# One register per packed block, one first-layer batch per quad, and spreads and indices by quads in a graph network on one core

## The chip, the cores and the metric

The kernel runs on one core of one Trainium2 chip. A core has a matrix engine (TensorE, "PE" in the profile, with its weight loads as "PEld"), a vector engine (VectorE, "DVE"), an activation engine (ScalarE, "ACT"), GpSimd ("POOL") and SyncE ("SP"), which here only issues transfers. The metric is the device time of one launch in microseconds, the median of several runs. TensorE runs at 1.2 or 2.4 GHz as the throttle grants it; the profile's PEclk is the granted clock as a share of full speed.

## The reference

Four graph layers follow each other over 12,500 nodes with 128 features and 200,000 edges, sorted by `dst`. After each, the input is added and the rows are normalised. Only the first matters here:

```python
edge_index = jnp.stack([src, dst])
def _L0_gnn_ref(x, edge_index, edge_weight, W, b):
    hidden = jnp.einsum('ni,oi->no', x, W) + b
    dst = edge_index[0]
    src = edge_index[1]
    msgs = edge_weight[:, None] * hidden[src]
    return jax.ops.segment_sum(msgs, dst, num_segments=x.shape[0])
x = _layernorm(x + _L0_gnn_ref(x, edge_index, edge_weight, L0_gnn_W, L0_gnn_b))
```

So in this layer a row of `hidden` is read at the sorted end of each edge, weighed, and added at the other end, which lies anywhere.

## The kernel before, in words

Nodes are numbered anew: those that have edges at the sorted end get ranks in order, the others come behind them. 128 nodes are a block (98 blocks), 128 edges a tile, 4 tiles a quad (512 edges, 391 quads), 4 quads a group (98 groups). Since an average node has 16 edges, a quad touches about 32 ranks.

**The prologue** (`prologue`) finds the ranks and packs the nodes' features by rank into `xTr`, in 14 steps of 7 blocks. In each step VectorE counts, TensorE sums over blocks, VectorE turns this into ranks (`number`, L427) and writes the step's start ranks to `starts_at`. ScalarE waits for them, loads them into registers (`starts_of_step`, L178), and then places each block: TensorE multiplies the block's features with a selection matrix (L312) and the blocks' node ids likewise (L313), ScalarE copies the features to `xTr` at the first register (L338) and the ids to `id_row` at the first (L341) and at the second register (L343), the place among the nodes without edges. Two PSUM banks alternate. Meanwhile SP loads features and begins the four accumulators in memory (`begin_sums`, L240), a burst of transfers per step that it issues when the step before has been multiplied.

**The first edge stage** (`edges_sum0`) uses these engines as a pipeline, each with its own written-out loop over quads (`pipelined`, L87). A stage in it is a function with a lag: at place q it runs for quad q minus its lag. The first two groups (8 quads) are written out, the middle is a hardware loop over pairs of groups, the last pair is written out again.

- SP loads a group's relative ranks `rel`, its digits, weights, sources and first blocks `meta` (L505), for two groups at a time.
- The table `tab` holds the rows of `hidden` by rank in SBUF. It is made in 25 batches of 4 blocks: TensorE multiplies (L548), VectorE adds the bias (L622). Five batches come ahead of the first quad, the other twenty in the second group, five ahead of each of its quads (`batches_of`, L493).
- VectorE makes the selection matrices `spread` of a whole group in two operations of 2048 (`spread_group`, L638), two quads ahead of the group's first (lag -2).
- TensorE loads the quad's four first blocks into registers, multiplies the sources' digits (L567), reads the rows of `tab` through `spread` (16 passes, L574) and, one quad behind, sums edges of a tile that have the same source (L585).
- ScalarE weighs the rows (L601) and copies the sums out (L609).
- VectorE compares sources (L648), masks and counts duplicates (L656, L658) and, once per group, makes the indices at which the sums are added; duplicates go to a trash row (`indices`, L665 to L673).
- GpSimd adds each tile's sums to one of four accumulators in memory, by one indirect transfer per tile, 1564 in all (L531). It waits for the group's indices, the quad's sums and the accumulator's last transfer. `pool_wait` is a wait and a no-op.

Behind this stage lie a node phase, the second layer's edges, and so on; none of them is edited.

Of the kernel before, what the change touches and what calls it, by code (L numbers as in the profile page):

```python
# [86 lines left out]
def pipelined(eng, stages):  # L87
# [16 lines left out]
    with eng.Fori(1, last) as i:  # L104
        for q in range(body):
            quad(i, q)
# [71 lines left out]
def starts_of_step(nc, of, n):  # L178


    nc.engines[mybir.EngineType.Activation].nop(nofuse=True)
    why = "a block's first rank, and where its window among the nodes without edges begins: both count nodes"
    return nc.values_load_multi_w_load_instructions(of[0:1, n * STEP:(n + 1) * STEP, :].rearrange("o b i -> o (b i)"), engines=[mybir.EngineType.Activation], min_val=0, max_val=NP - P, skip_runtime_bounds_check_because=why)[1]


def prologue(nc, a, t, keep, xTr):

    with ExitStack() as ctx:
# [19 lines left out]
        starts_at = m.sb("starts_at", [P, NB, 2], I32)  # L208
# [107 lines left out]
        def _(act):  # L316
# [12 lines left out]
            for n in range(STEPS):  # L329
# [4 lines left out]
                for b in range(n * STEP, (n + 1) * STEP):  # L334
                    full, empty = starts_of[2 * (b % STEP):2 * (b % STEP) + 2]
# [7 lines left out]
                    act.copy(id_row[:, bass.ds(empty, P)], packed_ps[b % 2][0:1, P:2 * P]).then_inc(ids_placed, 1)  # L343
# [16 lines left out]
        def _(v):  # L360
# [66 lines left out]
            def number(n):  # L427
# [9 lines left out]
                v.tensor_copy(starts_at[:, of, 0], first_rank[:, of])  # L437
                v.tensor_tensor(starts_at[:, of, 1], first_rank[:, of], after_empty[:, of], ALU.add).then_inc(starts_made, 1)
# [17 lines left out]
def edges_sum0(nc, a, t, keep, xTr):  # L456

    with ExitStack() as ctx:
# [4 lines left out]
        src, srcf, dup, flag, ix = m.sb("src", [P, 2, TILES], I32), m.sb("srcf", [P, 2, TILES]), m.sb("dup", [P, 2, TILES]), m.sb("flag", [P, TILES]), m.sb("ix", [P, 2, TILES], U32)  # L463
        away = m.sb("away", [P, TILES])
# [18 lines left out]
        BATCHES, BATCHES_FIRST, BATCHES_PER_QUAD = -(-NB // QUAD), 5, 5  # L483
# [9 lines left out]
        def batches_of(n, j):  # L493

            if not isinstance(n, int) or n != 1:
                return range(0)
            lo = BATCHES_FIRST + BATCHES_PER_QUAD * j
            return range(min(BATCHES, lo), min(BATCHES, lo + BATCHES_PER_QUAD))

        @block.sync  # L500
        def _(sp):
# [3 lines left out]
            def load(n, h, k):  # L505
                if any_yet(QUADS * free(n)):
                    sp.wait_ge(weighted_made, QUADS * free(n))
                    sp.wait_ge(ix_made, free(n))
# [29 lines left out]
        def _(pe):  # L538
# [5 lines left out]
            def multiply(i):  # L544
                if i >= 2:
                    pe.wait_ge(tab_made, i if i < BATCHES_FIRST else 1 + i)
# [6 lines left out]
            pe.wait_ge(tab_made, 1 + BATCHES_FIRST)  # L553
# [34 lines left out]
            pipelined(pe, [(spread_quad, 0), (sum_quad, 1)])  # L588
# [25 lines left out]
        def _(v):  # L614
# [12 lines left out]
            def add_biases(n, h, k, j):  # L627
                for i in batches_of(n, j):
                    add_bias(i)
            v.wait_ge(fixed_made, 1)  # L630

            def spread_group(n, h, k):
                v.wait_ge(edges_in[h], landed(k, EDGE_DMAS))
                if any_yet(QUADS * free(n)):
                    v.wait_ge(row_made, QUADS * free(n))
                v.tensor_copy(srcf[:, h, :], src[:, h, :])
                for half in range(2):
                    spread_half = v.tensor_tensor(spread[:, h, half, :], rel[:, h, :], fixed_ps[:, P + half:P + half + 1].broadcast_to([P, GE]), ALU.is_equal)  # L638
                spread_half.then_inc(spread_made, 1)

            def compare(n, h, k, j):
                q = QUADS * n + j
                v.wait_ge(spread_made, made(n))
# [16 lines left out]
            def indices(n, h, k):  # L660
# [1049 lines left out]
```

## Time and profile before

| what | value |
|---|---|
| median of 3 runs | 9870.43 us (9865.9 to 9874.09) |
| the profiled execution's own time | 9865.99 us |
| its span in the profile | 9864.2 us |
| mean granted TensorE clock | 0.826 |
| instructions | 189262 |
| moved by the DMA engines | 1129.14 MB |

The span lies within 2 us of the profiled execution's time, so microseconds of the trace can be set against the run's time as they are. The profiled execution is 4.4 us below the median. Times in rows count from the span's start. An engine's busy time leaves out waits, branches, register work and the issue of transfers.

### The profile page before, as it was taken

How to read it: one execution, taken by the hardware profiler on the slowest of the kernel's cores; microseconds unless marked ns; L12 is line 12 of the kernel's file. 1: busy time of each engine (PE TensorE's matmuls, PEld its weight loads, DVE VectorE, ACT ScalarE, POOL GpSimd, SP SyncE). 2: the span in 40 equal slices, each digit the busy share in tenths (PEclk: the TensorE clock that was granted, in tenths of full speed). 3: DMA queues.
4: the chain of work that ended last, by engine and by line, in shares of the span. 5: the costliest groups of instructions: out<-in, count | busy, mean ns of one | idle time of the engine just before them, and what ended most of it. 6: DMA issues, size and time to landing. Idle time of an engine off the chain costs nothing. (4 is left out here: it accounts for less than half of the span.)

```text
span 9864.2 us, 189262 instructions
## 1 busy us (share of the span) xinstructions
PE 6849.9 (69%) x44907; PEld 5986.6 (61%) x44907; DVE 4868.6 (49%) x10288; ACT 3499.4 (35%) x12056; POOL 7360.2 (75%) x6750
## 2 busy tenths in 40 slices
PE   5655555555544499999999788888888655555554
PEld 3544444444443288888887588888887455555554
DVE  4544444444443633333333677777777533333333
ACT  3222222222221244444444455555555233333333
POOL 4588888888888577777776677777775777777776
PEclk5777777777776799999999998989998877777777
DMA  6344444444444844444444666666665422222222
GB/s 195 45 54 55 54 53 55 54 53 56 53 53 49 248 134 132 135 131 132 134 132 131 182 185 185 185 185 183 185 186 178 148 79 79 82 79 79 82 79 80
DMA packets 1010022, 1129.14 MB, mean 114 GB/s; under 512 B 307273, under 2 KB 748428, under 8 KB 1009615
## 3 DMA queue, kind: packets, MB, share of 16 engines
q0 software_dynamic: 425472, 583.57, 30.3%
q1 hardware_dynamic: 584438, 544.28, 18.4%
q8 instruction: 45, 0.74, 0.0%
q14 instruction: 67, 0.55, 0.0%
HBM read 812.71 MB, written 320.94 MB: 115 GB/s over the span
## 5 line engine op out<-in xcount | busy, mean ns | idle before, releaser
L531 POOL DMA_INDIRECT acc<-edge_sums,edge_ix x1564 | 2412.9, 1543 | 601.8 <-issue 285.3
L985 POOL DMA_INDIRECT edge_rows<-kv,edge_ix x1532 | 1464.7, 956 | 480.8 <-issue 438.7
L985 POOL DMA_INDIRECT edge_rows<-a,edge_ix x1532 | 1445.9, 944 | 478.7 <-issue 451.7
L985 POOL DMA_INDIRECT edge_rows<-types,edge_ix x1532 | 1445.7, 944 | 466.9 <-issue 458.7
L585 PE MATMUL edge_sum_psum<-edge_weighted,edge_equal 128*128 128x128 f32 x3128 | 513.0, 317 | 1337.8 <-ACT edge_weighted L601 1337.8
L585 PEld LDWEIGHTS edge_sum_psum<-edge_weighted,edge_equal 128*128 128x128 f32 x3128 | 466.2, 229 | 1353.2 <-issue 1353.2
L1129 DVE TENSOR_TENSOR edge_spread<-edge_rel,edge_place_psum 128x512 f32<-128x512 bf16 x782 | 502.4, 684 | 1214.3 <-PE edge_msg_psum L1073 1196.4
L574 PE MATMUL edge_row_psum<-edge_tab,edge_spread 128*128 x6256 | 926.1, 309 | 0.0
L574 PEld LDWEIGHTS edge_row_psum<-edge_tab,edge_spread 128*128 128x128 f32 x6256 | 848.7, 218 | 109.2 <-issue 109.2
L1403 PE MATMUL edge_q_psum<-rows_tab,edge_spread 128*128 x6256 | 878.5, 300 | 46.4 <-issue 42.9
L1203 PE MATMUL edge_in_psum<-keep_ident,edge_rows 128*128 128x128 f32 x1564 | 329.6, 347 | 835.9 <-DMA edge_rows<-types,edge_ix 805.4
L1070 PEld LDWEIGHTS edge_msg_psum<-rows_tab,edge_spread 128*128 128x128 f32 x6256 | 769.0, 194 | 190.9 <-issue 190.9
L1275 DVE TENSOR_TENSOR edge_hot<-edge_place_psum,edge_last 128x512 f32<-128x512 f32 x391 | 270.4, 692 | 1207.8 <-PE edge_red_psum L1222 1204.0
L1403 PEld LDWEIGHTS edge_q_psum<-rows_tab,edge_spread 128*128 128x128 f32 x6256 | 828.4, 214 | 62.6 <-issue 62.3
L609 ACT COPY edge_sums<-edge_sum_psum 128x512 f32<-128x512 f32 x391 | 233.3, 597 | 1729.7 <-DMA acc<-edge_sums,edge_ix 1665.4
L1203 PEld LDWEIGHTS edge_in_psum<-keep_ident,edge_rows 128*128 128x128 f32 x1564 | 208.6, 170 | 926.7 <-DMA edge_rows<-types,edge_ix 682.5
L1070 PE MATMUL edge_msg_psum<-rows_tab,edge_spread 128*128 x6256 | 769.5, 277 | 0.0
L601 ACT ACTIVATE edge_weighted<-edge_row_psum,edge_w 128x128 f32<-128x128 f32 x1564 | 452.3, 383 | 552.0 <-PE edge_row_psum L574 531.4
L1222 PE MATMUL edge_red_psum<-edge_hot,edge_back 128*128 128x128 f32 x3128 | 595.5, 355 | 0.0
L1246 ACT COPY sums_acc<-edge_red_psum 128x128 f32 x1564 | 417.1, 267 | 467.2 <-PE edge_red_psum L1222 338.9
L1488 ACT COPY sums_acc<-edge_red_psum 128x254 f32 x1564 | 578.1, 370 | 0.2 <-issue 0.2
L648 DVE TENSOR_TENSOR edge_equal<-edge_src_psum,edge_srcf 128x512 f32<-128x512 f32 x391 | 268.7, 687 | 624.2 <-PE edge_src_psum L567 624.0
(213 smaller groups left out, 13789.8 us busy)
## 6 DMA issues: line engine op xcount, KB each, us to landing
edge_rel<-rel SPq DMA_DIRECT2D x196, 512.0 KB
hot<-edge_hot SPq DMA_DIRECT2D x391, 256.0 KB
edge_hot<-hot SPq DMA_DIRECT2D x391, 256.0 KB
edge_far<-far SPq DMA_DIRECT2D x98, 512.0 KB
edge_rel<-rel SPq DMA_DIRECT2D x391, 128.0 KB
acc<-edge_sums,edge_ix POOLq DMA_INDIRECT x1564
edge_rows<-a,edge_ix POOLq DMA_INDIRECT x1532
edge_rows<-kv,edge_ix POOLq DMA_INDIRECT x1532
```

What stands on the lines that cost most here:

```text
L531: pool.indirect_dma_start(out=t[f"acc{e % ACCS}"][:, :], out_offset=bass.IndirectOffsetOnAxis(ap=ix[:, h, e:e + 1], axis=0), in_=sums[:, h ...
L574: mm = pe.matmul(row_ps[j % 2][:, c * D:(c + 1) * D], spread[:, h, half, e * P:(e + 1) * P], rows, start=half == 0, stop=half == 1)
L585: mm = pe.matmul(sum_ps[j % 2][:, c * D:(c + 1) * D], equal[:, j % 2, c, :], weighted[:, j % 2, c, :], start=True, stop=True)
L601: ins = act.activation(weighted[:, j % 2, c, :], row_ps[j % 2][:, c * D:(c + 1) * D], ACT.Copy, scale=w[:, h, e:e + 1])
L985: pool.indirect_dma_start(out=self.rows[:, h, e, :], out_offset=None, in_=table[:, :], in_offset=bass.IndirectOffsetOnAxis(ap=ix[:, h, e:e ...
L1070: pe.matmul(ps[:, c * D:(c + 1) * D], spread[:, j % 2, half, c * P:(c + 1) * P], rows, start=False, stop=False)
L1129: ins = v.tensor_tensor(spread[:, j % 2, half, :], rel[:, h, j * QE:(j + 1) * QE], place_ps[:, P + half:P + half + 1].broadcast_to([P, QE] ...
L1203: mm = pe.transpose(in_ps[j % 2][:, c * P:(c + 1) * P], g.rows[:, h, j * QUAD + c, :], keep.ident[:, :])
L1222: mm = pe.matmul(red_ps[j % 2][:, c * P:(c + 1) * P], back[:, j % 2, c * P:(c + 1) * P], hot[:, j % 2, c * P:(c + 1) * P], start=True, sto ...
L1246: act.copy(acc[:, 0, bass.ds(at[c], P)], red_ps[j % 2][:, c * P:(c + 1) * P]).then_inc(copied, 1)
L1403: mm = pe.matmul(q_ps[j % 2][:, c * D:(c + 1) * D], spread[:, j % 2, half, c * P:(c + 1) * P], rows, start=half == 0, stop=half == 1)
L1488: act.copy(acc[:, :, bass.ds(at[c] + 1, P - 1)], red[:, :, c, 1:P]).then_inc(copied, 1)
```

## The change

Three things change.

In the prologue a block keeps one register, its first rank. `starts_at` holds one number per block, and the place among the nodes without edges is worked out as that rank plus a constant. One operation of VectorE per step falls away.

In the first edge stage the batches are dealt out anew: two come ahead of the first quad, and one goes with each quad from then on (`batch_behind`), so that batch q + 2 is multiplied at quad q and the last at quad 22. TensorE multiplies it after it has waited for the spread and for the batch before. For this TensorE and VectorE write three pairs of groups out ahead of their loop in place of one (`PEELED`).

The spreads and the indices are made by quads: two operations of 512, one quad ahead (lag -1), and four index operations per quad on 4 numbers in place of 16. The order at a place on VectorE is spread of q + 1, compare, count, indices, bias. `spread_made` and `ix_made` count quads, and all who wait for them wait by quads: SP's loads, TensorE, and GpSimd, which now waits for indices at each quad.

```diff
-def pipelined(eng, stages):
+def pipelined(eng, stages, peeled=1):
...
     for q in range(min(lag for _, lag in stages), body):
         quad(0, q)
-    with eng.Fori(1, last) as i:
+    for i in range(1, peeled):
+        for q in range(body):
+            quad(i, q)
+    with eng.Fori(peeled, last) as i:
...
-    return nc.values_load_multi_w_load_instructions(of[0:1, n * STEP:(n + 1) * STEP, :].rearrange("o b i -> o (b i)"), engines=[mybir.EngineType.Activation], min_val=0, max_val=NP - P, skip_runtime_bounds_check_because=why)[1]
+    return nc.values_load_multi_w_load_instructions(of[0:1, n * STEP:(n + 1) * STEP], engines=[mybir.EngineType.Activation], min_val=0, max_val=NP - P, skip_runtime_bounds_check_because=why)[1]
...
-        starts_at = m.sb("starts_at", [P, NB, 2], I32)
+        starts_at = m.sb("starts_at", [P, NB], I32)
...
-                    full, empty = starts_of[2 * (b % STEP):2 * (b % STEP) + 2]
+                    full = nc.s_assert_within(starts_of[b % STEP], 0, P * b, skip_runtime_bounds_check_because="no more nodes with edges than nodes lie in front of a block")
...
-                    act.copy(id_row[:, bass.ds(empty, P)], packed_ps[b % 2][0:1, P:2 * P]).then_inc(ids_placed, 1)
+                    act.copy(id_row[:, bass.ds(full + (NP - P - P * b), P)], packed_ps[b % 2][0:1, P:2 * P]).then_inc(ids_placed, 1)
...
-                v.tensor_copy(starts_at[:, of, 0], first_rank[:, of])
-                v.tensor_tensor(starts_at[:, of, 1], first_rank[:, of], after_empty[:, of], ALU.add).then_inc(starts_made, 1)
+                v.tensor_copy(starts_at[:, of], first_rank[:, of]).then_inc(starts_made, 1)
...
-        BATCHES, BATCHES_FIRST, BATCHES_PER_QUAD = -(-NB // QUAD), 5, 5
+        BATCHES, BATCHES_FIRST, PEELED = -(-NB // QUAD), 2, 3
...
+        def batch_behind(n, j):
+
+            i = QUADS * n + j + BATCHES_FIRST if isinstance(n, int) else BATCHES
+            return i if i < BATCHES else None
...
-                    sp.wait_ge(ix_made, free(n))
+                    sp.wait_ge(ix_made, QUADS * free(n))
...
-                if j == 0:
-                    pool_wait(pool, ix_made, made(n))
+                pool_wait(pool, ix_made, made(QUADS * n + j))
...
-                for i in batches_of(n, j):
-                    multiply(i)
-                if len(batches_of(n, j)):
-                    pe.wait_ge(tab_made, 2 + batches_of(n, j)[-1])
                 if j == 0:
                     pe.wait_ge(edges_in[h], landed(k, EDGE_DMAS))
-                    pe.wait_ge(spread_made, made(n))
+                pe.wait_ge(spread_made, made(q))
+                if isinstance(n, int):
+                    pe.wait_ge(tab_made, 1 + min(BATCHES, q + BATCHES_FIRST))
+                if batch_behind(n, j) is not None:
+                    multiply(batch_behind(n, j))
...
-            def spread_group(n, h, k):
-                v.wait_ge(edges_in[h], landed(k, EDGE_DMAS))
-                if any_yet(QUADS * free(n)):
-                    v.wait_ge(row_made, QUADS * free(n))
-                v.tensor_copy(srcf[:, h, :], src[:, h, :])
+            def spread_quad(n, h, k, j):
+                if j == 0:
+                    v.wait_ge(edges_in[h], landed(k, EDGE_DMAS))
+                if any_yet(QUADS * (n - 2) + j + 1):
+                    v.wait_ge(row_made, QUADS * (n - 2) + j + 1)
+                if j == 0:
+                    v.tensor_copy(srcf[:, h, :], src[:, h, :])
                 for half in range(2):
-                    spread_half = v.tensor_tensor(spread[:, h, half, :], rel[:, h, :], fixed_ps[:, P + half:P + half + 1].broadcast_to([P, GE]), ALU.is_equal)
+                    spread_half = v.tensor_tensor(spread[:, h, half, j * QE:(j + 1) * QE], rel[:, h, j * QE:(j + 1) * QE], fixed_ps[:, P + half:P + half + 1].broadcast_to([P, QE]), ALU.is_equal)
...
-            def indices(n, h, k):
+            def indices(n, h, k, j):
...
-                v.wait_ge(dup_made, quads_through(n))
+                v.wait_ge(dup_made, made(q))
...
                 for s in added:
-                    if any_yet(16 * PER_ACC * free(n)):
-                        v.wait_ge(s, 16 * PER_ACC * free(n))
-                v.tensor_tensor(ix[:, h, :], flag[:, :], srcf[:, h, :], ALU.add).then_inc(ix_made, 1)
-
-            pipelined(v, [(at_group(spread_group), -2), (add_biases, 0), (compare, 0), (count, 0), (at_group(indices), 3)])
+                    if any_yet(16 * (PER_ACC * (n - 2) + j + 1)):
+                        v.wait_ge(s, 16 * (PER_ACC * (n - 2) + j + 1))
+                v.tensor_tensor(ix[:, h, of], flag[:, :], srcf[:, h, of], ALU.add).then_inc(ix_made, 1)
+
+            pipelined(v, [(spread_quad, -1), (compare, 0), (count, 0), (indices, 0), (add_biases, 0)], PEELED)
```

## Rows read from the trace of the kernel before

**Rows 1.** The page: busy us, share of the span and instructions of each engine.
```profile
PE 6849.9 (69%) x44907; PEld 5986.6 (61%) x44907; DVE 4868.6 (49%) x10288; ACT 3499.4 (35%) x12056; POOL 7360.2 (75%) x6750
```

**Rows 2.** Timeline of GpSimd: start us, us, instruction [idle before <-releaser].
```profile
293.63 1.62 POOL L531 DMA_INDIRECT acc<-edge_sums,edge_ix  x1 [90.09 <-DVE edge_ix L673]
...
358.07 1.54 POOL L531 DMA_INDIRECT acc<-edge_sums,edge_ix  x1 [35.05 <-DVE edge_ix L673]
...
1006.64 1.54 POOL L531 DMA_INDIRECT acc<-edge_sums,edge_ix  x1 [0.30 <-issue]
1008.49 1.54 POOL L531 DMA_INDIRECT acc<-edge_sums,edge_ix  x1 [0.31 <-issue]
...
3216.65 1.54 POOL L531 DMA_INDIRECT acc<-edge_sums,edge_ix  x1 [0.30 <-DMA acc<-edge_sums,edge_ix]
```

**Rows 3.** Timeline of all engines, 292 to 312 us.
```profile
292.01 0.23 DVE L665 TENSOR_SCALAR edge_away<-edge_srcf,edge_trash 128x16 f32<-128x16 f32 x1
...
292.66 0.69 DVE L622 TENSOR_TENSOR edge_tab<-edge_tab_psum,edge_b 128x512 f32<-128x512 f32 x1
...
298.27 2.08 PE L548 MATMUL edge_tab_psum<-edge_w,packed_xTr 128*128 128x128 f32 x8 [0.78 <-DVE edge_tab L622]
...
304.48 0.58 PE L567 MATMUL edge_src_psum<-edge_digits,edge_place_value 2*128 2x512 bf16 x1 [1.26 <-DVE edge_tab L622]
...
311.03 1.16 PE L548 MATMUL edge_tab_psum<-edge_w,packed_xTr 128*128 128x128 f32 x8 [0.78 <-DVE edge_tab L622]
```

**Rows 4.** Timeline of ScalarE in the prologue, steps 3 and 12.
```profile
98.71 0.27 ACT L338 COPY packed_xTr<-pro_packed_psum 128x128 f32 x1 [8.55 <-issue]
...
233.37 0.27 ACT L338 COPY packed_xTr<-pro_packed_psum 128x128 f32 x1 [2.80 <-PE pro_packed_psum L313]
```

**Rows 5.** Register loads of two lines: duration ns min/median/max, first and last start.
```profile
L183 ACTq TENSOR_LOAD <-pro_starts_at x14: 1222/4115/9867, 52.0 to 242.9; - x14
...
L183 ACTq TENSOR_LOAD <-pro_starts_at x1: 4108/4108/4108, 77.5 to 77.5; - x1
...
L183 ACTq TENSOR_LOAD <-pro_starts_at x1: 7295/7295/7295, 91.2 to 91.2; - x1
...
L183 ACTq TENSOR_LOAD <-pro_starts_at x1: 1222/1222/1222, 231.8 to 231.8; - x1
...
L183 ACTq TENSOR_LOAD <-pro_starts_at x1: 3044/3044/3044, 242.9 to 242.9; - x1
...
L175 PEldq TENSOR_LOAD <-edge_meta x4: 328/330/335, 1012.0 to 1023.2; - x4
```

**Rows 6.** Groups by line and form: busy us, mean ns | idle us before.
```profile
L1129 DVE TENSOR_TENSOR edge_spread<-edge_rel,edge_place_psum 128x512 f32<-128x512 bf16 x782 | 502.4, 684 | 1214.3 <-PE edge_msg_psum L1073 1196.4 <-DMA edge_meta<-meta 17.8
...
L638 DVE TENSOR_TENSOR edge_spread<-edge_rel,edge_fixed_psum 128x2048 f32<-128x2048 bf16 x196 | 438.9, 2281 | 0.0
...
L648 DVE TENSOR_TENSOR edge_equal<-edge_src_psum,edge_srcf 128x512 f32<-128x512 f32 x391 | 268.7, 687 | 624.2 <-PE edge_src_psum L567 624.0
```

**Rows 7.** Timeline of all engines, first edge stage's start.
```profile
267.62 0.69 DVE L622 TENSOR_TENSOR edge_tab<-edge_sum_psum,edge_b 128x512 f32<-128x512 f32 x1 [0.63 <-PE edge_sum_psum L548]
...
271.13 4.48 DVE L638 TENSOR_TENSOR edge_spread<-edge_rel,edge_fixed_psum 128x2048 f32<-128x2048 bf16 x2
...
277.12 3.74 PE L574 MATMUL edge_row_psum<-edge_tab,edge_spread 128*128 x16
...
281.11 2.05 PE L574 MATMUL edge_row_psum<-edge_tab,edge_spread 128*128 x16
...
284.21 0.60 ACT L609 COPY edge_sums<-edge_sum_psum 128x512 f32<-128x512 f32 x1
```

**Rows 8.** Stretches beside three register loads: busy us by engine, PEclk, DMA, GB/s.
```profile
77.50:81.60 4.10, 2.52 (x8) 1.17 (x8) 1.63 (x6) 0.00 (x0) 3.19 (x4) 0.50 1.10 336
91.20:98.50 7.30, 2.52 (x8) 1.17 (x8) 1.29 (x6) 0.00 (x0) 3.88 (x4) 0.50 1.12 347
242.90:246.00 3.10, 2.52 (x8) 1.17 (x8) 1.24 (x6) 0.00 (x0) 0.00 (x0) 0.50 0.00 0
```

More of the change, by code:

```diff
@@ L181, in starts_of_step @@
     nc.engines[mybir.EngineType.Activation].nop(nofuse=True)
-    why = "a block's first rank, and where its window among the nodes without edges begins: both count nodes"
-    return nc.values_load_multi_w_load_instructions(of[0:1, n * STEP:(n + 1) * STEP, :].rearrange("o b i -> o (b i)"), engines=[mybir.EngineType.Activation], min_val=0, max_val=NP - P, skip_runtime_bounds_check_because=why)[1]
+    why = "a block's first rank counts the nodes with edges in the blocks in front of it"
+    return nc.values_load_multi_w_load_instructions(of[0:1, n * STEP:(n + 1) * STEP], engines=[mybir.EngineType.Activation], min_val=0, max_val=NP - P, skip_runtime_bounds_check_because=why)[1]
 def prologue(nc, a, t, keep, xTr):
@@ L491, in batch_bank @@
             return sum_ps[1] if i < BATCHES_FIRST and i % 2 else tab_ps
[L493 to L498, printed above, removed]
+        def batch_behind(n, j):
+            i = QUADS * n + j + BATCHES_FIRST if isinstance(n, int) else BATCHES
+            return i if i < BATCHES else None
         @block.sync
@@ L545, in multiply @@
                 if i >= 2:
-                    pe.wait_ge(tab_made, i if i < BATCHES_FIRST else 1 + i)
+                    pe.wait_ge(tab_made, 1 + i)
                 for c, b in enumerate(batch_blocks(i)):
@@ L586, in sum_quad @@
                 mm.then_inc(sum_made, 1)
-            pipelined(pe, [(spread_quad, 0), (sum_quad, 1)])
+            pipelined(pe, [(spread_quad, 0), (sum_quad, 1)], PEELED)
         @block.scalar
@@ L627, in add_biases @@
             def add_biases(n, h, k, j):
-                for i in batches_of(n, j):
-                    add_bias(i)
+                if batch_behind(n, j) is not None:
+                    add_bias(batch_behind(n, j))
             v.wait_ge(fixed_made, 1)
-            def spread_group(n, h, k):
-                v.wait_ge(edges_in[h], landed(k, EDGE_DMAS))
-                if any_yet(QUADS * free(n)):
-                    v.wait_ge(row_made, QUADS * free(n))
-                v.tensor_copy(srcf[:, h, :], src[:, h, :])
+            def spread_quad(n, h, k, j):
[5 more added lines that the diff above has]
+                    v.tensor_copy(srcf[:, h, :], src[:, h, :])
                 for half in range(2):
-                    spread_half = v.tensor_tensor(spread[:, h, half, :], rel[:, h, :], fixed_ps[:, P + half:P + half + 1].broadcast_to([P, GE]), ALU.is_equal)
+                    spread_half = v.tensor_tensor(spread[:, h, half, j * QE:(j + 1) * QE], rel[:, h, j * QE:(j + 1) * QE], fixed_ps[:, P + half:P + half + 1].broadcast_to([P, QE]), ALU.is_equal)
                 spread_half.then_inc(spread_made, 1)
@@ L642, in compare @@
                 q = QUADS * n + j
-                v.wait_ge(spread_made, made(n))
+                v.wait_ge(spread_made, made(q))
                 v.wait_ge(src_made, made(q))
```

19 lines of the change are left out of this document (10 added, 9 removed).

## The prediction, made before the change was run

> **What bounds the kernel now.** I read the page first. GpSimd is busy 75% of the span, more than any other engine [rows 1], so it is the first to look at in the stage that the diff edits, the first edge stage. Hence the timeline of GpSimd alone. Its first scatter starts at 293.63, the seventeenth at 358.07 after an idle time of 35.05 us, the last at 3216.65 [rows 2]. Between the seventeenth and the last lie 1547 steps, 1.8478 us each: 1.54 us for the instruction and 0.30 us between two. That pace never changes, so from 358.07 on the stage is 1548 scatters in a row and nothing that VectorE, TensorE or ScalarE do shortens it. Only three stretches can give time: what lies ahead of 293.63, the one gap, and the pace itself.
>
> Next, the timeline of all engines in the gap. TensorE's source matmul of the second group's first quad stands at 304.48, behind a chain of five batches, and the other three quads of the group stand behind five each likewise [rows 3]: a batch is 8 matmul passes (1.16 us, or 2.08), then a bias add on VectorE, then the next. The second group's four quads pay for twenty batches before GpSimd gets its indices, and indices come only once per group. That is the whole 35 us.
>
> Then the stretch ahead. In the prologue each of 14 steps ends in a wait of ScalarE: 8.55 us idle before the copy at 98.71, and the cause is not another engine but its own register load [rows 4, 5]. The step's seven blocks then run at a fixed pace, so every microsecond taken from a register load moves the rest.
>
> **The gap.** After the change one batch goes with each quad (quads 0 to 22) and the indices come by quad. Does a quad take longer than GpSimd's four scatters, 4 x 1.8478 = 7.39 us? The loop goes through TensorE and VectorE: batch 1.16 [rows 3], register load and start 0.6 (the load alone is 0.33) [rows 5], source matmul 0.4 (0.58 at the slow level) [rows 3], hand-over 0.15, then on VectorE compare, mask and reduce at 0.69 each and 0.03 between (2.16) [rows 6], the four index operations 0.65 (292.01 to 292.66) and the bias add 0.69 [rows 3]. Sum 5.8 us. TensorE's own work in it is 1.16 + 0.6 + 0.4 + 2.05 for the rows + 1.1 for the sums (eight passes again) = 5.3 [rows 3, 7]. VectorE's is two spreads of 512 (0.684 each, against 2.28 for the one of 2048; 1.4 with their starts) + 2.16 + 0.65 + 0.69 = 4.9 [rows 6]. The finer spread costs 8 x 0.684 - 2 x 2.28 = 0.9 us a group on an engine that has 2.5 us a quad to spare: hidden by GpSimd; with that cover gone it would be 98 x 0.9 = 88 us. All three are under 7.39, so GpSimd is never starved and the gap goes: 35.05 less the usual 0.30 = **34.7 us**. Bounds: 0 if the loop takes about 9 us (rival C), 34.7 at most.
>
> **The first scatter.** Today VectorE adds five batches, then spreads 2048 twice (271.13, 4.48 us), and the indices wait for four quads. Afterwards: second bias add ends at 267.62 + 0.69 = 268.31; cast and two short spreads end at 269.85; one loop of 5.8 us brings bias add 2 to 275.65; then batch 1.16, start 0.6, source matmul 0.4, rows 2.05, sums 1.0, end 280.9; the copy 0.60 and GpSimd's start 0.3: 281.8 [rows 7]. With the slow level of TensorE in the first quad (3.74 against 2.05 for the rows) it is 283.5. I take 282.2: **11.4 us** earlier than 293.63. The trace doesn't show when the first edge loads landed, only that nobody waited for them at 271.13; if VectorE must wait until then, 2.7 us of it are lost. Bounds 8 and 12.
>
> **GpSimd's waits.** The change gives it one more wait and no-op in three of four quads, 293 in all. The group boundary, where today's trace has the extra one, is the scatter at 1008.49: 1.85 us after the one before, like every other [rows 2]. Price zero. The other new waits stand on VectorE: the indices of a quad wait until the scatters of the quad eight earlier have landed, and behind that wait stand the bias add and the next spread. GpSimd then still has seven quads made, 52 us. SP's loads wait for the same number of quads as before.
>
> **The register load.** One instruction fills 14 registers now, 7 afterwards; the second copy of the ids reaches its place by an addition in the register step that already stands before that copy. Its 14 durations, by step, are 2.40, 3.94, 4.11, 7.30, 4.05, 7.49, 4.14, 7.55, 1.68, 7.47, 4.12, 9.87, 1.22 and 3.04 us (minimum, median and maximum in rows 5). Two things set them. One is traffic: 347 GB/s lie beside step 3's load and none beside step 13's [rows 8]. The other I infer: without traffic step 12 took 1.22 and step 13 took 3.04. The steps begin 56 bytes apart, so the even ones start on 16 bytes and the odd ones don't. A four-register load takes 0.33 [rows 5]. With 0.1 of overhead and 0.22 a read, one wide read gives 0.33, three wide and two single ones 1.2, fourteen single ones 3.1: all three rows fit. With 7 registers the steps begin 28 bytes apart, and only every fourth starts on 16: four reads there, seven elsewhere. So odd steps halve, and even ones hardly move (five reads become seven narrower ones or four).
>
> The copy starts 0.2 us after the load, but not before 1.6 us from the load's start, when the matmul is there (233.37 against 231.8) [rows 4, 5]. Saved in the odd steps: 1.95 + 3.6 + 3.7 + 3.75 + 3.7 + 4.9 + 1.5 = 23.1. In the even ones: 0.35 in each of steps 2, 6 and 10 (seven reads at the 0.52 us that an odd step's read costs in traffic), 0.8 in step 4, 0.5 in step 0, 0.3 in step 8: 2.6. Sum **25.7 us**. Bounds: about 1.5 if traffic alone sets the loads, and 49 if every load falls under the 1.6 us. I stay by the halving since the no-traffic rows carry it.
>
> The Trainium skill, page "Runtime: NRT & Kernel Launch", section "Instruction fetch mechanics", says that a load of registers costs about 200 ns per register, even in bulk. By that rule each load would fall by 1.4 us, from 2.8 to 1.4, at most 20 us in all; the 3.04 us of step 13 agrees with it (0.22 a register), the 1.22 us of step 12 doesn't (0.09).
>
> **Sum.** 34.7 + 11.4 + 25.7 = 71.8 us. From the profiled execution's 9865.99 that leaves 9794.2; the median shown lies 4.4 above that execution, so 9798.
>
> **Rivals.**
> A, as above: 9798, with its own range of 9785 to 9812. 0.64.
> B, the register loads end when the burst of transfers ends, not when their reads do. For it: step 3's load ended with the burst. Against it: step 2's load took 4.11 beside 336 GB/s, and the traffic didn't end with it [rows 5, 8]. Only step 13 saves, 1.5: 34.7 + 11.4 + 1.5 = 47.6, time 9823. 0.14.
> C, TensorE at its slow level (1.2 GHz) through the first 23 quads. Then the quad is TensorE's: 2.08 + 0.6 + 0.58 + 3.74 + 2.08 = 9.1 us [rows 3, 7], 1.7 over GpSimd's 7.39, and 22 x 1.6 to 1.7 give back 36. Saved: 71.8 - 36, time 9834. For it: TensorE does fall to 2.08 in today's chain, where it idles 0.78 in each 2.9 us. Against it: at 5.3 busy of 5.8 us it idles less, and work without a pause has brought it back each time (3.74, then 2.05). 0.09.
> B and C together: 12 us saved, 9859, within 0.2%. 0.02.
> E, all loads under the 1.6 us: 34.7 + 11.4 + 49 = 95, time 9775. 0.08.
> D, the other sign: VectorE's index operations hold GpSimd up. There are 293 more sets of them, 0.65 us each; if each stopped a scatter for its whole length, that is 190 us, net 118 slower, time 9988. It decides at 71.8 / 293 = 0.25 us a set. Against it: today 98 sets run beside the scatters, and those keep 1.8478. 0.03.
> The Trainium skill states such a rule ("SBUF — State Buffer", section "Who interferes with whom": a VectorE instruction with two SBUF inputs or in a two-port mode and a GpSimd instruction exclude each other). By it D would hold in part; the even pace of the scatters does not show it here.
>
> **Range and chances.** 9777 to 9828 holds A and B and half of E, and leaves out C, D and the rest, just under 2 in 10. Faster by over 0.2% (20 us, about what a measurement of this kernel can tell from none): A, B, C and E, 0.95. Within: 0.02. Slower: 0.03.
>
> **What the profile after would show.** Scatters from about 282 minus the prologue's gain, that is near 256, with no idle time over 2 us among them and the same 1.85 between; a last scatter near 3145. Register loads: odd steps near 3.7, step 13 near 1.6, none at 7. TensorE's batches spread over 23 quads at 1.1 to 1.2 us. Wrong would be: loads still at 7.4 (B), idle times of 1 to 2 us every fourth scatter in the first 23 quads (C), scatters longer than 1.54 (D). Later stages should keep their lengths.

## The result, and the profile after

| what | before | after |
|---|---|---|
| median, 4 runs each on one chip | 9870.17 us (9865.9 to 9874.09) | 9810.48 us (9809.37 to 9814.77) |
| the profiled execution's own time | 9865.99 us | 9810.69 us |
| mean granted TensorE clock | 0.826 | 0.828 |

The ratio is 0.9944, with a 95% interval of 0.9931 to 0.9956: 59.7 us less, against a forecast of 71.8. The predicted time was 9798, the range 9777 to 9828.

First the page after, as in [rows 1]. VectorE has gained 239 us of busy time and 1744 instructions, GpSimd nothing.

```profile
span 9808.9 us, 193327 instructions
...
PE 6920.1 (71%) x44907; PEld 6041.7 (62%) x44907; DVE 5107.2 (52%) x12032; ACT 3494.8 (36%) x12056; POOL 7361.5 (75%) x6750
```

Next GpSimd's timeline, which answers to [rows 2]: first scatter, sixteenth, seventeenth, last.

```profile
267.48 1.62 POOL L530 DMA_INDIRECT acc<-edge_sums,edge_ix  x1 [72.65 <-ACT edge_sums L607]
...
295.32 1.54 POOL L530 DMA_INDIRECT acc<-edge_sums,edge_ix  x1 [0.30 <-issue]
297.17 1.54 POOL L530 DMA_INDIRECT acc<-edge_sums,edge_ix  x1 [0.30 <-issue]
...
3155.39 1.54 POOL L530 DMA_INDIRECT acc<-edge_sums,edge_ix  x1 [0.31 <-DMA acc<-edge_sums,edge_ix]
```

The seventeenth scatter has the usual 0.30 us ahead of it where [rows 2] has 35.05. The stage is one row of 1564 scatters, (3155.39 - 267.48) / 1563 = 1.8477 us apart. The first is released by ScalarE's copy of the sums now, no longer by the indices. It starts 26.15 us earlier than before, the last one 61.3 us earlier.

The start of the stage on all engines, as in [rows 3, 7].

```profile
253.76 0.69 DVE L620 TENSOR_TENSOR edge_tab<-edge_sum_psum,edge_b 128x512 f32<-128x512 f32 x1 [0.48 <-PE edge_sum_psum L547]
254.44 2.47 DVE L639 TENSOR_TENSOR edge_spread<-edge_rel,edge_fixed_psum 128x512 f32<-128x512 bf16 x4
...
257.79 3.02 PE L572 MATMUL edge_row_psum<-edge_tab,edge_spread 128*128 x16
...
261.58 1.13 PE L547 MATMUL edge_tab_psum<-edge_w,packed_xTr 128*128 128x128 f32 x8 [0.78 <-DVE edge_tab L620]
...
266.06 0.60 ACT L607 COPY edge_sums<-edge_sum_psum 128x512 f32<-128x512 f32 x1
...
266.74 1.13 PE L547 MATMUL edge_tab_psum<-edge_w,packed_xTr 128*128 128x128 f32 x8 [0.84 <-DVE edge_tab L620]
```

Two batches begin at 261.58 and 266.74: the loop through TensorE and VectorE takes 5.2 us a quad, 2.2 less than GpSimd's four scatters.

The operations that have become finer, by line and form (as in [rows 6]):

```profile
L639 DVE TENSOR_TENSOR edge_spread<-edge_rel,edge_fixed_psum 128x512 f32<-128x512 bf16 x782 | 501.3, 682 | 17.7 <-issue 17.6
...
L649 DVE TENSOR_TENSOR edge_equal<-edge_src_psum,edge_srcf 128x512 f32<-128x512 f32 x391 | 268.0, 686 | 276.9 <-PE edge_src_psum L565 266.3 <-DVE edge_spread L639 10.1
...
L668 DVE TENSOR_SCALAR edge_away<-edge_srcf,edge_trash 128x4 f32<-128x4 f32 x391 | 96.6, 247 | 14.0
```

The last of them in the kernel before, by the same view:

```profile
L665 DVE TENSOR_SCALAR edge_away<-edge_srcf,edge_trash 128x16 f32<-128x16 f32 x98 | 27.7, 283 | 3.5
```

The spread costs 501.3 us in place of 438.9, and an index operation on 4 numbers takes 247 ns in the mean, little less than the 283 on 16. All of it lies under GpSimd.

Last the prologue's register loads, as in [rows 5], with steps 3, 4 and 13 by themselves, and ScalarE's first copies of steps 3 and 4, as in [rows 4].

```profile
L186 ACTq TENSOR_LOAD <-pro_starts_at x14: 1544/4063/5884, 53.4 to 230.9; - x14
...
L186 ACTq TENSOR_LOAD <-pro_starts_at x1: 5111/5111/5111, 89.4 to 89.4; - x1
...
L186 ACTq TENSOR_LOAD <-pro_starts_at x1: 3054/3054/3054, 104.1 to 104.1; - x1
...
L186 ACTq TENSOR_LOAD <-pro_starts_at x1: 1544/1544/1544, 230.9 to 230.9; - x1
```

```profile
94.64 0.27 ACT L341 COPY packed_xTr<-pro_packed_psum 128x128 f32 x1 [6.93 <-issue]
...
107.35 0.27 ACT L341 COPY packed_xTr<-pro_packed_psum 128x128 f32 x1 [4.57 <-PE pro_packed_psum L316]
```

Step 13's load is half of the old one, as forecast. Step 3's isn't: 5.11 us, not 3.7. By step the fourteen are 2.39, 2.78, 1.55, 5.11, 3.05, 5.88, 5.65, 5.20, 2.97, 5.07, 5.34, 5.42, 1.75 and 1.54 us. The wait from a step's ranks to its first copy summed to 72.1 us before and is 57.4 now; the seven blocks behind it take 8.1 to 8.4 us in each step of both kernels. The prologue's last copy comes at 240.66 in place of 254.47.

So the 61.3 us at the last scatter are 13.8 in the prologue, 12.3 between its last copy and the first scatter (39.2 to 26.8) and 34.7 in the gap, 60.8 together, and a rest of 0.5 in the pace. Of these the profiled executions give 6 us back in later stages that nobody edited (they are 55.3 us apart); the medians say 59.7. The unedited stages behind the last scatter took 6644 to 6671 us in the traces of this case, so the 6 us are within what they vary by themselves.

### The profile page after: what moved, and what is told of

It reads as the page before. It is cut to its first block and busy times, and to the rows that moved or that the text cites. A ratio compares the mean times of both kernels' runs of the same rounds, so it can differ in the third digit from the quotient of the medians.

```text
span 9808.9 us, 193327 instructions
## 1 busy us (share of the span) xinstructions
PE 6920.1 (71%) x44907; PEld 6041.7 (62%) x44907; DVE 5107.2 (52%) x12032; ACT 3494.8 (36%) x12056; POOL 7361.5 (75%) x6750
## 5 line engine op out<-in xcount | busy, mean ns | idle before, releaser
L572 PE MATMUL edge_row_psum<-edge_tab,edge_spread 128*128 x6256 | 980.7, 321 | 0.0
L572 PEld LDWEIGHTS edge_row_psum<-edge_tab,edge_spread 128*128 128x128 f32 x6256 | 900.2, 229 | 110.4 <-issue 110.4
L1225 PEld LDWEIGHTS edge_red_psum<-edge_hot,edge_back 128*128 128x128 f32 x3128 | 571.5, 273 | 0.0
```

What stands on the lines that cost most here:

```text
L572: mm = pe.matmul(row_ps[j % 2][:, c * D:(c + 1) * D], spread[:, h, half, e * P:(e + 1) * P], rows, start=half == 0, stop=half == 1)
L1225: mm = pe.matmul(red_ps[j % 2][:, c * P:(c + 1) * P], back[:, j % 2, c * P:(c + 1) * P], hot[:, j % 2, c * P:(c + 1) * P], start=True, sto ...
```

## The experiments

Four questions: do the parts add up, what in the edge part does which work, what sets a register load, and is there a better version. Times are set against the kernel before, run on the same chip at the same time, as a ratio with its 95% interval where there were several runs of each. The diffs show the lines that matter.

**The prologue's part alone.** The kernel before with `starts_at` and the copies of the change.

```diff
-        starts_at = m.sb("starts_at", [P, NB, 2], I32)
+        starts_at = m.sb("starts_at", [P, NB], I32)
```

> The kernel before with the prologue's part of the change alone (one register per block, one operation of VectorE less per step). Theory R (a register load is made of reads, 0.22 us each without traffic and about 0.75 beside a burst of transfers, and a start off a 16-byte boundary turns every register into a read of its own): the fourteen loads take about 54 us instead of 68, the first scatter comes 14 us earlier than the 293.6 of before, the gap of 35 us ahead of the seventeenth scatter stays, time about 9856. Rival H (the loads halve, as forecast): first scatter 26 us earlier, 9844. Rival B (a load ends when the burst ends): first scatter 2 us earlier, 9868.

Measured: 9863.58 us against 9877.38, ratio 0.9984 (0.9975 to 0.9993). In GpSimd's timeline the first scatter stands 15.8 us earlier and the gap stays:

```profile
277.86 1.62 POOL L530 DMA_INDIRECT acc<-edge_sums,edge_ix  x1 [86.54 <-DVE edge_ix L672]
...
339.87 1.54 POOL L530 DMA_INDIRECT acc<-edge_sums,edge_ix  x1 [32.61 <-DVE edge_ix L672]
```

That is 13.8 us less, near the 14 of theory R and far from the 26 of the forecast. Its register loads (2.30, 3.60, 1.54, 5.83, 3.29, 5.89, 5.04, 4.68, 1.61, 5.39, 5.52, 5.52, 1.33, 1.53) are like those of the changed kernel. The part is worth some 14 to 16 us, not 25.7.

**The edge part alone.** The changed kernel with the prologue of before.

```diff
-        starts_at = m.sb("starts_at", [P, NB], I32)
+        starts_at = m.sb("starts_at", [P, NB, 2], I32)
```

> The kernel before with the first edge stage's part of the change alone. If the parts don't touch each other, the first scatter comes 12.3 us after-before difference earlier (at about 281.3), no gap over 2 us lies between scatters, and the time is 9870 - 34.7 - 12.3 = 9823. Rival S (the parts share a cost, for instance the finer spreads slow the start when the transfers of the prologue are still under way): above 9830.

Measured: 9836.1 us, ratio 0.9958 (0.9945 to 0.9972). First scatter 13.5 us earlier than before's, no gap, last scatter at 3168.02. The product of the two ratios is 0.9942; both parts together gave 0.9944. They add, within their intervals. The execution traced here took 9818.78 us and the four others 9834 to 9840, so its rows may flatter the kernel.

```profile
280.13 1.62 POOL L531 DMA_INDIRECT acc<-edge_sums,edge_ix  x1 [75.00 <-ACT edge_sums L608]
...
3168.02 1.54 POOL L531 DMA_INDIRECT acc<-edge_sums,edge_ix  x1 [0.30 <-issue]
```

**Which edit closes the gap (one way).** The changed kernel with the old dealing of batches: five ahead, then five ahead of each quad of the second group.

```diff
-        BATCHES, BATCHES_FIRST, PEELED = -(-NB // QUAD), 2, 3
+        BATCHES, BATCHES_FIRST, BATCHES_PER_QUAD, PEELED = -(-NB // QUAD), 5, 5, 3
...
-                if batch_behind(n, j) is not None:
-                    multiply(batch_behind(n, j))
+                for i in batches_of(n, j):
+                    multiply(i)
...
-            pipelined(v, [(spread_quad, -1), (compare, 0), (count, 0), (indices, 0), (add_biases, 0)], PEELED)
+            pipelined(v, [(spread_quad, -1), (add_biases, 0), (compare, 0), (count, 0), (indices, 0)], PEELED)
```

> The changed kernel with the batches dealt out as before (five ahead, then five at each quad of the second group) and all else as changed: spreads and indices by quads. Theory G (the gap is the twenty batches between two groups, and indices by quad only let GpSimd use the quads that are ready): each quad of the second group takes 14 to 18 us against GpSimd's 7.39, so four idle times appear around the fifth to eighth quad; the last of these quads is ready at about the same place as before, and as GpSimd has done three of its quads meanwhile (22 us), some 13 of the 35 us come back, and the first scatter is 3 us later. Time about 9826. Rival I (indices by quad alone close the gap): 9811 to 9814.

Measured: 9835.97 us against 9864.02, ratio 0.9973 (0.9963 to 0.9983). GpSimd's timeline has four idle times where before had one:

```profile
290.64 1.54 POOL L532 DMA_INDIRECT acc<-edge_sums,edge_ix  x1 [6.48 <-ACT edge_sums L610]
...
303.76 1.54 POOL L532 DMA_INDIRECT acc<-edge_sums,edge_ix  x1 [6.04 <-ACT edge_sums L610]
...
317.19 1.54 POOL L532 DMA_INDIRECT acc<-edge_sums,edge_ix  x1 [6.34 <-ACT edge_sums L610]
...
333.71 1.54 POOL L532 DMA_INDIRECT acc<-edge_sums,edge_ix  x1 [9.44 <-ACT edge_sums L610]
```

Less the usual 0.30 each, they lose 27.1 us, where I had expected some 22: three of these scatters follow each other at 13.1 and 13.4 us and the last at 16.5, against GpSimd's 7.39. I had let the quads made in advance cover more of it than they do; by the program's order the sums of a quad stand behind the next quad's five batches on TensorE, which no run tests by itself. Indices by quad alone save 7.6 of the 34.7, about half of the 13 expected. The first scatter stands at 262.15, 27.1 us behind the prologue's last copy, as in the changed kernel (26.8): five batches ahead in place of two cost it nothing that shows, where I had expected 3 us.

**Which edit closes the gap (the other way).** The kernel before with one batch per quad, but spreads and indices still by groups.

```diff
-            pipelined(v, [(at_group(spread_group), -2), (add_biases, 0), (compare, 0), (count, 0), (at_group(indices), 3)])
+            pipelined(v, [(at_group(spread_group), -2), (compare, 0), (count, 0), (at_group(indices), 3), (add_biases, 0)], PEELED)
```

> The kernel before (its prologue, spreads and indices by groups) with the batches dealt out one per quad, two ahead. Theory G: the first group's four quads with a batch each take about 5 us each, indices come after the fourth, so the first scatter is at about 297 against 293.6 of before; the second group is ready before GpSimd has done the first, so no gap. Saved 35 - 4, time about 9839. Rival I (the gap needs indices by quad): a gap of over 10 us stays, above 9850.

Measured: 9837.63 us, ratio 0.9974 (0.9964 to 0.9985). First scatter at 296.69, no gap ahead of the seventeenth:

```profile
296.69 1.62 POOL L532 DMA_INDIRECT acc<-edge_sums,edge_ix  x1 [90.98 <-DVE edge_ix L673]
...
326.38 1.54 POOL L532 DMA_INDIRECT acc<-edge_sums,edge_ix  x1 [0.30 <-DMA acc<-edge_sums,edge_ix]
```

The dealing of batches alone closes the gap. What the work by quads adds is the early start: the first scatter of the edge part alone stands at 280.13 beside this 296.69, 16.6 us, of which 1.9 lie in the prologue. From the prologue's last copy to the first scatter it takes 39.2 us before, 41.4 here, and 26.8 to 27.1 in all three kernels with the work by quads, whether two batches stand ahead or five.

**Registers that start on 16 bytes.** The changed kernel, each step's seven numbers in a row of eight.

```diff
-        starts_at = m.sb("starts_at", [P, NB], I32)
+        starts_at = m.sb("starts_at", [P, STEPS, 8], I32)
...
-                v.tensor_copy(starts_at[:, of], first_rank[:, of]).then_inc(starts_made, 1)
+                v.tensor_copy(starts_at[:, n, 0:STEP], first_rank[:, of]).then_inc(starts_made, 1)
```

> The changed kernel with starts_at laid out as 8 numbers per step, so that each step's seven registers start on 16 bytes. Theory R: four reads in place of seven, so the loads of steps 3, 5, 6, 7, 9, 10 and 11 fall from 5.1 to 5.9 us to about 3.0, as steps 4 and 8 have it today; the first scatter comes 16 us earlier (near 251), time about 9794. Rival P (a load costs by its number of registers and the traffic, wherever it starts): loads as they are, 9810.

Measured: 9800.76 us against 9877.38, ratio 0.9923 (0.9909 to 0.9936). First scatter at 244.67, 22.8 us earlier than in the changed kernel. The loads are at most 3.28 us. The execution traced took 9778.65 us, the four others 9797 to 9807; by the medians the layout is worth some 16 us on top of the change, as expected:

```profile
L186 ACTq TENSOR_LOAD <-pro_starts_at x14: 960/2564/3277, 52.4 to 208.2; - x14
```

**A burst that comes later.** The changed kernel; the transfers of a step (the four accumulators' rows and the features) are issued when the third block of the next step has been multiplied, so that none should lie beside a register load.

```diff
             for n in range(1, STEPS):
+                if n > 1:
+                    sp.wait_ge(packed_made, STEP * (n - 1) + 3)
                 begin_sums(n)
```

> The changed kernel with one more wait on SP: the burst of transfers that begins a step's part of the accumulators is issued after the third block of the step has been multiplied, so after the step's register load and beside the copies. Theory R: every load is free of traffic, 1.5 to 1.8 us, each first copy 1.8 to 2 us after the ranks, in all 32 us less waiting, first scatter near 236, time about 9778. Rival Q (the transfers take their time wherever they stand, and the late burst holds up the features, the counting rows or the end of the prologue): the blocks' 8.14 us per step grow or the prologue ends on transfers, and less than 15 us are saved, above 9795.

Measured: 9790.51 us, ratio 0.9913 (0.99 to 0.9927), first scatter 30.0 us earlier than in the changed kernel. From step 3 on the loads are 0.97 to 1.73 us:

```profile
L186 ACTq TENSOR_LOAD <-pro_starts_at x14: 971/1544/3402, 52.4 to 201.0; - x14
...
L186 ACTq TENSOR_LOAD <-pro_starts_at x1: 1527/1527/1527, 122.8 to 122.8; - x1
```

The second row, step 6, didn't fit my account. In the windows view (columns as in [rows 8]) a burst's tail, the last zeros and then the features, still lay beside that load, and it took 1.53 us all the same:

```profile
122.80:124.50 1.70, 1.57 (x5) 0.94 (x6) 0.86 (x5) 0.00 (x0) 1.13 (x2) 0.50 1.08 321
```

The changed kernel's step 3 and 4 loads, by the same view, for comparison:

```profile
89.10:94.20 5.10, 2.52 (x8) 1.17 (x8) 1.18 (x5) 0.00 (x0) 3.78 (x4) 0.50 1.12 346
...
104.20:107.20 3.00, 2.52 (x8) 1.16 (x8) 1.14 (x5) 0.00 (x0) 2.23 (x3) 0.50 1.14 342
```

321 GB/s and 346 GB/s are nearly the same traffic; a read costs 0.22 us in the one and 5.11 / 7 = 0.73 in the other. "Traffic" as such is not what makes it dear.

**Fourteen registers with the later burst.** The edge part alone, with the later burst.

```diff
+                if n > 1:
+                    sp.wait_ge(packed_made, STEP * (n - 1) + 3)
```

> The changed edge stage with the prologue of before (fourteen registers in one load, starts 56 bytes apart) and SP's late burst. Theory R: free of traffic, every odd step's load takes 3.0 us (fourteen reads) and every even one's 1.2 (five reads), for all steps from the fourth on. Theory P (number of registers, not the start, sets a load; the 1.22 and 3.04 of before were chance): all steps alike, near 2 to 3 us.

Measured: 9786.7 us against 9866.65, ratio 0.9919 (0.9903 to 0.9934). The loads by step: 3.39, 4.37, 1.23, 3.84, 1.22, 3.04, 1.23, 3.08, 1.23, 4.05, 1.22, 3.03, 1.23, 4.32. Two neighbours:

```profile
L186 ACTq TENSOR_LOAD <-pro_starts_at x1: 3035/3035/3035, 114.5 to 114.5; - x1
...
L186 ACTq TENSOR_LOAD <-pro_starts_at x1: 1233/1233/1233, 127.1 to 127.1; - x1
```

The same fourteen registers take 1.22 to 1.23 us where they start on 16 bytes and, where undisturbed, 3.03 to 3.08 where they don't. The transfers' tail lies beside these loads too:

```profile
114.50:117.50 3.00, 2.52 (x8) 1.17 (x8) 1.28 (x5) 0.00 (x0) 2.21 (x3) 0.50 1.08 322
```

So 322 GB/s beside a load of fourteen reads leave it at 3.04 us. Three of the odd steps from step 3 on took 3.8 to 4.3; I don't know why.

**The same load twice.** Why do fourteen reads take 7.4 us and seven 5.3, not 3.7? Either many reads in one instruction cost less each, or the later reads are cheap. The changed kernel, each step's seven-register load made twice in a row (the second serves the copy of the ids).

```diff
                 starts_of = starts_of_step(nc, starts_at, n)
+                starts_again = starts_of_step(nc, starts_at, n)
```

> The changed kernel with each step's load of seven registers made twice, one right behind the other (the second set serves the copy of the ids). Each takes about 5.3 us today when it stands beside a burst. Open is why fourteen reads cost 7.4 us and not twice 5.3. Theory L (a read is dearer in the first 5 us of a burst than in its last part): the second load of a step takes 2 to 3 us and the two together about 7.5, like one of fourteen. Rival M (many reads in one instruction cost less each, wherever they stand): the second load takes 5 us as well until the burst is over, the two together 9 us or more.

Measured, one run: 9837.98 us against 9872.96. The pairs beside a burst are 5.76 + 1.66, 5.07 + 2.32, 4.25 + 3.14, 5.20 + 1.96, 4.55 + 2.74, 4.23 + 3.05 and 4.50 + 2.75 us: each sums to about 7.3, what one load of fourteen takes. Three more pairs from step 2 on stand beside bursts. In steps 4 and 8, whose seven numbers take four reads, both loads are dear: 3.06 + 3.11 and 3.09 + 3.08. In step 11, which has two bursts one right behind the other, they are 4.85 + 4.47. Step 3's pair (the second row is the two together), and the window beside its first:

```profile
L186 ACTq TENSOR_LOAD <-pro_starts_at x1: 5755/5755/5755, 97.6 to 97.6; - x1
...
L186 ACTq TENSOR_LOAD <-pro_starts_at x2: 1663/3709/5755, 97.6 to 103.4; - x2
```

```profile
97.60:103.40 5.80, 2.52 (x8) 1.17 (x8) 1.23 (x6) 0.00 (x0) 3.78 (x4) 0.50 1.12 345
```

The reads are dear in the first 6 us or so and back at about 0.22 us afterwards, while the DMA engines still move 344 GB/s (103 to 104 us; 280 over the whole second load). The eight reads of steps 4 and 8 took 0.77 us each through 6.2 us, so the dear stretch is nearer 6 us than 5, and longer behind two bursts. Halving fourteen reads takes away the cheap ones.

**Which transfers do it.** A burst is one copy of features to the first accumulator (memory to memory), three writes of zeros from SBUF to the others, and one load of features. Two kernels move one kind each, for steps 1 to 13, behind the prologue's last copy. The total stays the same.

```diff
-                for k in range(1, ACCS):
+                for k in range(1, ACCS) if n == 0 else ():
...
             sp.wait_ge(ids_placed, 2 * NB)
...
+            for n in range(1, STEPS):
+                for k in range(1, ACCS):
+                    sp.dma_start(by_step(t[f"acc{k}"][0:NP, :], n), zero[:, :].rearrange("p (b f) -> p b f", f=D)).then_inc(zeroed, 16)
```

> The changed kernel with the 39 zero writes of the accumulators (steps 1 to 13) taken out of the steps and made behind the last copy, where they lengthen the prologue by some 50 us; the features' load and the copy of features to the first accumulator stay at each step's end. It asks which part of a burst makes a register load dear. If it is the zero writes: all loads free (1.54, or 0.97 in every fourth step). If it is the features' load or the copy from memory to memory, which lead the burst: loads of 3 us or more stay. Time near 9830, of no account.

> The changed kernel with the copies of features to the first accumulator (steps 1 to 13) taken out and made behind the last copy; zero writes and the features' load stay at each step's end. If the copy from memory to memory makes the loads dear: all loads at 1.54 and 0.97. If the zero writes do: 5 us as in the changed kernel. Time within 20 us of the changed kernel.

Measured, one run each. Zeros moved: 9858.05 us against 9872.07, all loads from step 1 on between 0.97 and 1.57 us, last copy of the prologue at 206.02. The writes then take their time behind it, and the first scatter comes at 296.18. Copies moved: 9827.73 us, loads as dear as ever, last copy at 245.16. The loads of the one and of the other:

```profile
L186 ACTq TENSOR_LOAD <-pro_starts_at x14: 967/1542/2674, 50.5 to 196.2; - x14
```

```profile
L186 ACTq TENSOR_LOAD <-pro_starts_at x14: 975/4947/6077, 52.7 to 235.4; - x14
```

It is the writes of zeros, from SBUF to memory, that have to be there for a read to be dear. The copies and the features alone kept the DMA engines as busy beside the loads, and those stayed at 1.54 us. Here is the window beside step 3's load in the kernel with the zeros moved:

```profile
85.17:86.71 1.54, 1.54 (x6) 0.89 (x6) 0.70 (x4) 0.00 (x0) 1.04 (x2) 0.50 1.15 354
```

Is it their issue by SP or their own reading of SBUF? In the changed kernel SP issues the three of step 3 from 87.88 to 91.84 us, beside a load from 89.4 to 94.5, which stays slow for 2.7 us after the last was issued:

```profile
87.88 3.96 SPq L246 DMA_DIRECT2D acc<-pro_zero  x3
```

The packets of SP's queue tell more. A transfer of a step is 912 packets, so the features and the copy, which come first in a burst, are 1824 together, and a burst 4560. Here are the packets of the changed kernel's step 4 from the burst's start to 106.4, and those of the whole burst:

```profile
q1 hardware_dynamic: 1640, 0.83, 63.7%
...
q1 hardware_dynamic: 4560, 2.29, 76.6%
```

Its load ran from 104.12 to 107.18. If the queue moves its transfers in the order of issue, no zeros had moved by 106.4, and the load's four reads took 0.76 us each all the same. In the doubled loads the cheap second load of step 3 began when 698 packets, zeros by the same order, were still to come:

```profile
q1 hardware_dynamic: 698, 0.35, 44.7%
```

Both speak for the issue and something that lasts some 3 us behind it, and against the packets themselves. No run tests it, and a few loads stayed cheap with the same issue beside them, such as 1.68 us in step 8 of the kernel before and 1.06 in step 7 of the kernel with rows of eight. The cause stays open.

**The changed kernel again, and both cures together.** Unedited, and with the rows of eight and the later burst, both on the chip of the fourteen registers above.

```diff
-        starts_at = m.sb("starts_at", [P, NB], I32)
+        starts_at = m.sb("starts_at", [P, STEPS, 8], I32)
...
+                if n > 1:
+                    sp.wait_ge(packed_made, STEP * (n - 1) + 3)
```

> The changed kernel itself, beside the other two on one chip: 0.994 of the kernel before, first scatter within 10 us of 267, as the loads' luck with the bursts goes.

> The changed kernel with both remedies, the late burst and steps that start on 16 bytes. Theory R: loads of four reads without traffic, 0.97 us, below the 1.6 us that the matmul needs anyway; beside the late burst alone (loads 1.53, copies 1.8 after the ranks) only 0.1 to 0.2 us a step is left, so the first scatter comes 1 to 4 us earlier than its 237.5 and the time is the same as the late burst's, 31 to 35 us under the changed kernel. Rival: the two gains add (21 and 31 us), 50 us under it.

Measured: the changed kernel 9806.41 us, ratio 0.9939 (0.9925 to 0.9952), first scatter at 268.06, last at 3155.97; both cures 9777.06 us, ratio 0.9909 (0.9894 to 0.9924), last scatter at 3122.96, last copy of the prologue at 208.22. This is the best version: 29 us under the changed kernel, where 31 to 35 were expected, with a median load of 0.98 us.

```profile
L186 ACTq TENSOR_LOAD <-pro_starts_at x14: 960/981/2766, 52.6 to 198.5; - x14
```

With the burst out of the way the half of the registers that the change saved is worth less: fourteen registers with the later burst give 9786.7, seven in rows of eight 9777.06, 9.6 us for the halving and the rows of eight together.

## Why the prediction was right, and the step that was not

**The gap: right.** 34.7 us forecast, 34.7 found, and the kernel with the batches alone shows the mechanism. The indices by quad, which the prediction named beside the batches, aren't needed for it. The loop per quad was 5.2 us, forecast 5.8: I had given the hand-overs a little too much, and with 7.39 to hide under it made no difference.

**The first scatter: right.** 11.4 us forecast after the prologue's gain, 12.3 found. The kernels with one half of the edge part each show that spreads and indices by quads give it, not the fewer batches ahead. Nobody waited for edge loads. TensorE's first quad of rows took 3.02 us, between the two values I had weighed.

**GpSimd's and VectorE's new waits: right**, at nothing. 1.8478 us between scatters before, 1.8477 after, with 293 more waits, no-ops and sets of index operations. Rival D is out: four times as many sets of VectorE operations beside the scatters left them at 1.54 us. The Trainium skill ("SBUF — State Buffer", section "Who interferes with whom") says that a VectorE instruction with two SBUF inputs contends with a GpSimd instruction that reads SBUF; no scatter here shows it, and no run tells why.

**The register loads: wrong in size**, 13.8 us in place of 25.7. Taken apart by the wait from ranks to first copy: the odd steps save 15.4 us (48.4 to 33.0), forecast 23.1; the even ones lose 0.6 (23.7 to 24.4), forecast a gain of 2.6; together 14.7. What held is the model of a free load, 0.22 us a read and one read for four registers from 16 bytes on: step 13's 1.54, and steps 4 and 8, which do start on 16 bytes, at 3.0 beside neighbours at 5.1 to 5.9. What failed is the step that "a read costs 0.52 us in traffic", 7.4 / 14. The rows read before the change held a second price: step 2 made five reads in 4.11 us [rows 5], 0.82 each. A price that differs between five reads and fourteen is no price per read but one that changes along the load, dear for some 6 us and cheap behind, as the doubled loads then showed. By 0.77 a read for the first 6.2 us, seven reads take 5.4 (5.1 to 5.9 measured), and fourteen 6.2 + 6 x 0.22 = 7.5 (7.3 to 7.5 measured). Steps 3, 5, 7 and 9 then gain 1.6 to 2.4 us each, where I had booked 3.6 to 3.75; step 11, beside two bursts, gained 4.5 of the 4.9. An even step that goes from five dear reads to seven loses some 1.2 (steps 6 and 10: 1.5 and 1.2) where I had booked a gain of 0.35. I saw the two prices and took the lower for all steps. The time stayed within the range, and within A's own, because the other two terms held and the 11.9 us too many are small beside it; the number by itself doesn't vouch for the price of a read.

**Rival B** (loads end with the burst) fell in the form I gave it: step 3's load ended at 94.5, and the transfers went on. The windows of the changed kernel behind it:

```profile
95.00:96.00 1.00, 0.36 (x2) 0.39 (x2) 0.00 (x0) 0.61 (x4) 0.25 (x1) 0.50 1.15 361
96.00:97.00 1.00, 1.00 (x5) 0.35 (x4) 0.04 (x1) 0.36 (x2) 0.00 (x0) 0.50 0.44 159
```

Its thought, that something in the burst and not the number of reads sets part of the time, was nearer than mine; the doubled loads are dear until a microsecond or two before the burst's end. In time the truth lies between A (9798) and B (9823). **Rival C** fell: the batches run at 1.13 us. **Rival E** needed all loads under 1.6 us. Only the later burst and the moved zeros came near (from step 3 on 0.97 to 1.73 and 0.97 to 1.56); there the prologue's last copy came 29.9 and 34.6 us earlier than in the changed kernel.

The Trainium skill's rule of some 200 ns per register ("Runtime: NRT & Kernel Launch", section "Instruction fetch mechanics") agrees with 3.03 / 14 = 0.22 us and 1.54 / 7 = 0.22 in loads that start elsewhere, not with 1.22 / 14 = 0.09 in those that start on 16 bytes, nor with 5.11 / 7 = 0.73 in a burst with the writes of zeros.

## What to carry to other kernels

When a stage is a row of equal instructions on one engine, price an edit only by its first, its gaps and its pace; the gap, the pace and the way from the prologue to the first were right here to a microsecond. When two rows give two prices for the same unit (0.82 and 0.52 a read), the cost isn't per unit: find out what it depends on before scaling it. A slow register load may be cured more cheaply by where its numbers start and by what SP issues beside it (together 29 us on top of the change) than by loading fewer registers (14 us).

## What the runs showed of the hardware

- A register load from SBUF on ScalarE takes 3.03 us for fourteen registers and 1.54 for seven, 0.22 each. Where its first number lies on 16 bytes it takes 1.22 and 0.97, which fits 0.22 a read if one read fills four registers.
- In a burst with writes from SBUF to memory, for some 6 us, a read mostly cost about 0.75 us (seven reads 5.1 to 5.9 us in the changed kernel and 3.3 to 6.0 over all kernels, eight reads 6.2), though a few loads stayed cheap; reads behind that are back at about 0.22 while 344 GB/s still move. Copies from memory to memory and loads of features, at 354 GB/s, do nothing of the kind (one run). What slows the read stays open.
- A wait and a no-op more ahead of a scatter on GpSimd, 293 times, cost nothing that the pace shows, 1.8478 us before and 1.8477 after.
- A VectorE index operation (TENSOR_SCALAR) on 4 numbers a partition takes 247 ns in the mean, on 16 numbers 283.
